# Rotating k head by head, and preparing a new pair's low value weights ahead of the root on GpSimd

## The edit

The swap of k on ScalarE is cut into four copies of 64x256 instead of two of 64x512, first both halves of head 0, then of head 1, with a signal for each head. GpSimd rotates k in four operations of 128x256 instead of two of 128x512, product and sum of one head and then of the other. TensorE waits for the second head of `kr` only ahead of its scores, which adds a wait in each unit. In the fourth step of a pair GpSimd makes the next pair's low value and gate weights before the root instead of after it. q's swap and rotation keep their form; their helpers are written out.

```diff
--- before.py
+++ after.py
@@ -300,7 +300,7 @@
                 def project_k(n):
                     p, b = divmod(n, B)
                     after(pe, ve_kcos, n)
-                    after(pe, ac_swk, n)
+                    after(pe, ac_swk, 2 * n)
                     if b == 0:
                         pe.wait_ge(w_k, p + 1)
                     project(ps_k, n, b, 2)
@@ -334,8 +334,8 @@
                 def scores(u):
                     after(pe, ve_wt, 2 * u)
                     pe.wait_ge(po_qr, u + 1)
-                    pe.wait_ge(po_kr, u + 1)
                     for h in range(2):
+                        pe.wait_ge(po_kr, 2 * u + h + 1)
                         a = h * T
                         pe.matmul(ps_aw[:, h, 0:T], kr[:, a:a + P], qr[:, a:a + T], start=True, stop=True)
                         pe.matmul(ps_aw[:, h, T:T + P], kr[:, a + P:a + T], qr[:, a + P:a + T], start=True, stop=True).then_inc(pe_a, 1)
@@ -470,7 +470,7 @@
                     pe.wait_ge(t_x1Ts, b + 1)
                     if b == 0 and tt == 0:
                         pe.wait_ge(ve_kcos, UNITS)
-                        pe.wait_ge(ac_swk, UNITS)
+                        pe.wait_ge(ac_swk, 2 * UNITS)
                         pe.wait_ge(ve_cum, UNITS)
                     if b > 0:
                         pe.wait_ge(t_max, TT * b)
@@ -626,17 +626,20 @@
                 def copy(o, i):
                     return act.activation(o, i, ACT.Copy)
 
-                def swap(n, src, dst, done, ready, used):
-                    act.wait_ge(ready, n + 1)
-                    after(act, used, n)
-                    copy(dst[0:64, :], src[64:128, :])
-                    copy(dst[64:128, :], src[0:64, :]).then_inc(done, 1)
-
                 def swap_q(n):
-                    swap(n, ps_q, swq, ac_swq, ve_qcos, po_qsin)
+                    act.wait_ge(ve_qcos, n + 1)
+                    after(act, po_qsin, n)
+                    copy(swq[0:64, :], ps_q[64:128, :])
+                    copy(swq[64:128, :], ps_q[0:64, :]).then_inc(ac_swq, 1)
 
                 def swap_k(n):
-                    swap(n, ps_k, swk, ac_swk, ve_kcos, po_ksin)
+
+                    act.wait_ge(ve_kcos, n + 1)
+                    after(act, po_ksin, 2 * n)
+                    for h in range(2):
+                        c = slice(h * T, (h + 1) * T)
+                        copy(swk[0:64, c], ps_k[64:128, c])
+                        copy(swk[64:128, c], ps_k[0:64, c]).then_inc(ac_swk, 1)
 
                 def exp_slots(n):
                     b = n % B
@@ -892,7 +895,7 @@
 
                 def times_cos(n, src, dst, ready, used, done):
                     ve.wait_ge(ready, n + 1)
-                    after(ve, used, n)
+                    after(ve, used, 2 * n if used is po_kr else n)
                     ve.tensor_tensor(heads(dst[:, :]), heads(src), cos2, ALU.mult).then_inc(done, 1)
 
                 def causal_scores(u):
@@ -1272,13 +1275,10 @@
                 def heads(a):
                     return a.rearrange("p (h t) -> p h t", h=2)
 
-                def times_sin(n, src, dst, ready, used, done):
-                    po.wait_ge(ready, n + 1)
-                    after(po, used, n)
-                    po.tensor_tensor(heads(dst[:, :]), heads(src[:, :]), sin2, ALU.mult).then_inc(done, 1)
-
                 def q_times_sin(n):
-                    times_sin(n, swq, qsin, ac_swq, po_qr, po_qsin)
+                    po.wait_ge(ac_swq, n + 1)
+                    after(po, po_qr, n)
+                    po.tensor_tensor(heads(qsin[:, :]), heads(swq[:, :]), sin2, ALU.mult).then_inc(po_qsin, 1)
 
                 def rotate_q(n):
                     po.wait_ge(ve_qcos, n + 1)
@@ -1287,11 +1287,16 @@
                     po.tensor_tensor(qr[:, :], qcos[:, :], qsin[:, :], ALU.add).then_inc(po_qr, 1)
 
                 def rotate_k(n):
-                    times_sin(n, swk, ksin, ac_swk, po_kr, po_ksin)
-                    po.wait_ge(ve_kcos, n + 1)
-                    po.wait_ge(po_ksin, n + 1)
-                    after(po, pe_a, 2 * n)
-                    po.tensor_tensor(kr[:, :], kcos[:, :], ksin[:, :], ALU.add).then_inc(po_kr, 1)
+
+                    for h in range(2):
+                        c = slice(h * T, (h + 1) * T)
+                        po.wait_ge(ac_swk, 2 * n + h + 1)
+                        after(po, po_kr, 2 * (n - 1) + h + 1)
+                        po.tensor_tensor(ksin[:, c], swk[:, c], sin, ALU.mult).then_inc(po_ksin, 1)
+                        po.wait_ge(ve_kcos, n + 1)
+                        po.wait_ge(po_ksin, 2 * n + h + 1)
+                        after(po, pe_a, 2 * (n - 1) + h + 1)
+                        po.tensor_tensor(kr[:, c], kcos[:, c], ksin[:, c], ALU.add).then_inc(po_kr, 1)
 
                 def inverse_root(u):
                     po.wait_ge(ve_ss, u + 1)
@@ -1333,11 +1338,11 @@
                             po.tensor_tensor(s1[q:q + 32, t], s1_raw[q:q + 32, t], s1[q:q + 32, t].bitcast(F32), ALU.subtract).then_inc(s1_ok, 1)
                             po.wait_ge(s1_ok, 3 + i)
                     else:
+                        if b == 3 and p + 1 < PAIRS:
+                            low_vg(p + 1)
                         inverse_root(u - 1)
                     if u == LAST - 1:
                         root(0, var1, root1, t_var1, t_root1)
-                    if b == 3 and p + 1 < PAIRS:
-                        low_vg(p + 1)
                     if b == 1:
                         low_wo(p)
                     q_times_sin(u + 1)
```

## The computation

```python
q = (hs @ Wq.T).reshape(B, T, H, DK)
k = (hs @ Wk.T).reshape(B, T, H, DK)
q = _rope(q, cos, sin)      # [x1*cos - x2*sin, x2*cos + x1*sin]
k = _rope(k, cos, sin)
v = (hs @ Wv.T).reshape(B, T, H, DV)
s = clip(hs @ Ws1.T @ Ws2.T + bs2, -32, 32)
z = cumlogsumexp(s, axis=2); es = exp(s); enz = exp(-z)
A = where(mask, q @ k.T * DK ** -0.5, 0)
ok = enz * (A @ es)
W2 = where(mask, (softmax(ok) * enz) @ es.T, 0)
o = W2 @ v
o_n = o * rsqrt(mean(o * o) + EPS) * g_norm_weight
x = layernorm(x + (o_n * silu(hs @ Wg.T)) @ Wo.T)
...
```

## The kernel as it stood

| what | value |
|---|---|
| median time; the profiled execution's own time; its span | 528.65 us; 528.4 us; 526.5 us |
| busy share of the span: TensorE, VectorE, ScalarE, GpSimd | 96%, 79%, 60%, 51% |
| 112 to 216 us: TensorE, VectorE, ScalarE, GpSimd busy, of 104 us; granted clock | 103.92, 85.55, 66.81, 61.35 us; 1.00 |
| all of TensorE's waits for GpSimd's `kr` (by the waits) | 1.1 us, 2 times |
| all of VectorE's waits for GpSimd's `rstd` | 0.7 us, 2 times |
| GpSimd's waits for ScalarE's swap; for VectorE's `ss` | 69.1 us, 46 times; 86.7 us, 31 times |
| ScalarE copy, 128x256 from PSUM (`val`), mean | 385 ns |
| GpSimd, 128x512, sine product and sum of k, mean | 1289 and 1280 ns |
| start of the first score matmul (L340) in three steps, b = 2, 3, 0 | 205.96, 218.99, 232.28 us |
| from the start of the turn (L418) to that of the next projection (L285), same three steps | 0.36, 0.72, 0.36 us |

### One profiled run, no edit

How to read it: one execution, slowest core, us unless ns; L and a number is a source line. 1 busy time by engine, 2 the same in 40 slices (tenths; PEclk the granted TensorE clock), 3 DMA queues, 4 the chain that set the end, 5 groups by cost and what they waited for, 6 DMA issues and landing times.

```text
span 526.5 us, 11181 instructions
## 1 busy us (share of the span) xinstructions
PE 506.5 (96%) x3730; PEld 440.7 (84%) x3730; DVE 415.9 (79%) x876; ACT 318.2 (60%) x909; POOL 268.7 (51%) x216
## 2 busy tenths in 40 slices
PE   5789999999999999999999999999999998999996
PEld 5668888888888888888888888888888876889895
DVE  3778888888888888888888888888888889767675
ACT  4555756575657565756575657566656564536533
POOL 2445664566456655765575557555755474112011
PEclk9899999999999999999999999999999999999999
DMA  8184020002000200020002000200000020000001
GB/s 293 62 334 172 1 86 2 21 1 87 2 21 2 85 1 21 2 87 1 21 2 86 2 22 1 85 2 21 2 1 2 0 82 2 0 1 21 22 1 41
DMA packets 5736, 22.35 MB, mean 42 GB/s; under 512 B 560, under 2 KB 1840, under 8 KB 4144
## 3 DMA queue, kind: packets, MB, share of 16 engines
q1 hardware_dynamic: 5680, 21.64, 11.5%
HBM read 20.59 MB, written 1.05 MB: 41 GB/s over the span
## 4 chain that ended last, share of the span: by engine, by line
PE 78%; DVE 2%; issue 1%; POOL 1%; ACT 1%; POOLq 0%; ACTq 0%; DVEq 0%
PE ps L285 45%; PE ps L340 5%; PE ps L351 3%; PE ps L418 2%; PE ps L410 2%; PE ps L409 2%; PE ps L341 2%; PE ps L385 2%; PE ps L480 2%; PE ps L503 2%; PE ps L375 1%; PE ps L400 1%; PE ps L386 1%; PE ps L369 1%; PE ps L353 1%
## 5 line engine op out<-in xcount | busy, mean ns | idle before, releaser
L1278 POOL TENSOR_TENSOR rot<-rot,con 128x512 f32<-128x512 f32 x64 | 82.5, 1289 | 71.7 <-ACT rot L627 69.1
L627 ACT ACTIVATE rot<-ps 64x512 f32<-64x512 f32 x128 | 75.9, 593 | 47.4 <-DVE rot L896 45.9
L285 PE MATMUL ps<-xh,wh 128*128 128x256 f32 x256 | 79.1, 309 | 6.2 <-DVE wl L984 6.2
L1299 POOL TENSOR_TENSOR rstd<-ss,con 128x4 f32<-128x4 f32 x32 | 33.3, 1042 | 86.7 <-DVE ss L958 86.7
L285 PE MATMUL ps<-xh,wl 128*128 128x256 f32 x256 | 73.5, 287 | 0.0
L285 PE MATMUL ps<-xl,wh 128*128 128x256 f32 x256 | 73.4, 287 | 0.0
L285 PEld LDWEIGHTS ps<-xh,wh 128*128 128x128 f32 x256 | 49.9, 195 | 11.6 <-issue 11.5
L927 DVE RECIPROCAL enzT<-cum 128x256 f32<-128x256 f32 x32 | 56.1, 1753 | 1.1
L685 ACT ACTIVATE sq<-ps 128x256 f32<-128x256 f32 x64 | 21.1, 383 | 58.2 <-PE ps L410 58.2
L285 PE MATMUL ps<-wh,xh 128*128 128x512 f32 x128 | 55.4, 433 | 0.2
L285 PE MATMUL ps<-wh,xl 128*128 128x512 f32 x128 | 50.5, 395 | 0.0
(11 more groups left out here) (145 smaller groups left out, 1459.8 us busy)
## 6 DMA issues: line engine op xcount, KB each, us to landing
wraw<-w_pairs SPq DMA_DIRECT2D x7, 1088.0 KB, 4.9
woraw<-wo_pairs SPq DMA_DIRECT2D x8, 256.0 KB, 2.6
ctxf<-ctx_feat SPq DMA_DIRECT2D x1, 2048.0 KB, 9.2
ctxt<-ctx_tok SPq DMA_DIRECT2D x1, 2048.0 KB, 13.7
acc<-x_tok SPq DMA_DIRECT2D x1, 1024.0 KB, 9.0
w1raw<-w SPq DMA_DIRECT2D x1, 1024.0 KB, 15.7
rot<-w SPq DMA_DIRECT2D x1, 1024.0 KB, 4.8
ctxf<-x_feat SPq DMA_DIRECT2D x1, 768.0 KB, 7.1
```

Source lines behind the costliest of these rows:

```text
L285: mm = pe.matmul(o, a, b, start=first and n == 0, stop=last and n == len(ops) - 1)
L627: return act.activation(o, i, ACT.Copy)
L1278: po.tensor_tensor(heads(dst[:, :]), heads(src[:, :]), sin2, ALU.mult).then_inc(done, 1)
L1299: po.tensor_tensor(rstd[:, :], ss[:, :], con[:, C_HALF:C_HALF + 4], ALU.pow).then_inc(po_rstd, 1)
```

## Measured

Faster: a run takes 0.85% less time than it did.

The kernel takes 524.03 us (median of 5 runs, 522.37 to 525.36) against 528.49 us before (528.34 to 529.04): ratio 0.9915, 95% interval 0.989 to 0.9941. The profiled execution took 524.03 us, its span is 522.2 us. The times after are spread over 3 us and go with the granted clock of TensorE over the whole span: 522.37 us at 1.000, 523.48 at 0.997 of full speed, and 524.03, 525.33 and 525.36 at 0.991 to 0.992. Two runs of the kernel before, timed beside the experiments, were at 1.000 as well and took 527.57 and 527.76 us, so at an equal clock the gain is 5.2 to 5.4 us, from the one run after that had it.

What follows compares the result with a forecast made beforehand. TensorE bounds the pair loop (busy 103.92 of 104 us). Gains of 2.5 to 4.6 us, less perhaps 1, and 1.5 to 2.5 us sum to about -4.2 us: 524.5 us predicted, range 522.3 to 527.6.

Steps and rivals of the forecast that it cites:

- that gap of 0.08 to 0.15 us a step: Before the first score matmul, all 31 steps: k's first head ready sooner gains 2.5 to 4.6 us in all.
- one more wait on TensorE: Between the two heads' scores: the added wait takes perhaps 1 us off the gain.
- ScalarE and GpSimd pay 0.35 and 0.4 us a step: k's swap and rotation in smaller operations: about 0.35 us more on ScalarE and 0.4 on GpSimd, both in idle time.
- The feared path: Longer ScalarE stretch pushes slot exponentials behind DVE's running sum; with the late root, 0.1 us a step or more, 532 us.
- the weights ahead of the root: Seven times, before TensorE's value projection: low value weights made in GpSimd's 2.04 us idle time gain 1.5 to 2.5 us.
- the root moves back by 0.4 to 0.5 us: After the moved weights: root and gated outputs come later, outputs to about 224.9, only just meeting the turn at 225.02.

## Afterwards

### Why the prediction was right, and which terms were not

The kernel went from 528.49 to 524.03 us; 524.5 us was forecast. **The cause of the gain is that TensorE no longer waits, in every step, for the whole rotated k before the first head's scores.** With head-by-head rotation alone, and GpSimd's order as before, the kernel took 523.12 us against 528.31. With the whole change and the one wait for the second head put back ahead of the first head, it took 529.14 us.

1. *The forecast: the score matmul starts 0.14 us behind GpSimd's sum; that gap of 0.08 to 0.15 us a step can be won, 2.5 to 4.6 us in 31 steps.* The mechanism is right and the size was too low. Three steps of a pair went from 12.95, 12.94 and 13.03 us to 12.80 each, which is 0.15, 0.14 and 0.23 us, and the fourth gained 0.15 us with the head-by-head rotation alone. Over the 29 steps from unit 2 to unit 31 that rotation alone takes away 4.97 us (378.96 to 373.99). The 0.15 us has two parts: the first score matmul starts 0.08 us sooner behind the last output pair, and the second head's scores follow 0.66 us behind the first's instead of 0.73. The 0.07 us of the second part was hidden in the duration of the first pair, listed with 0.67 us before and 0.60 after, and the low end of the forecast left it out. The third step gives more because k's sum came latest there: the next unit's first score matmul started 0.39 us behind the last output pair's listing, where 0.22 us is the pace without a wait. The forecast took every step for equal to the one it had read. (It also gives 205.77 as the time at which TensorE would have been free; its own pace of 0.22 us gives 205.66 + 0.22 = 205.88, and nothing in the sum hangs on it.)

2. *The forecast: one more wait on TensorE costs perhaps 1 us.* This size had no row behind it, and the wait cost nothing to be seen: the first head's last score matmuls start at 204.81 and the second head's first at 205.03, and before the change the same distance was 206.47 to 206.69.

3. *The forecast: ScalarE and GpSimd pay 0.35 and 0.4 us a step in idle time.* This held. ScalarE's four copies take 1.56 us where two took 1.20, and GpSimd's four operations 3.14 us (201.44 to 204.58 in one step) where two took 2.70 (203.12 to 205.82), and the step still got shorter. The feared path by which a longer ScalarE stretch delays VectorE's running sum did not open: over the whole kernel that sum waited 0.2 us for the slot exponentials.

4. *The forecast: the weights ahead of the root are worth another 1.5 to 2.5 us.* This term failed in the sum, though not by itself. With the new order alone the kernel took 526.98 us against 528.31 (ratio 0.9963 to 0.9981), the fourth step 12.94 us instead of 13.17: 0.23 us seven times, 1.6 us. On top of the head-by-head rotation it gave nothing: the fourth step is 13.02 us without it and 13.05 with it, and the kernel took 523.12 us (522.46 to 523.37) without and 524.03 (522.37 to 525.36) with it. The wait for the weights did vanish (the projection follows the turn by 0.35 us instead of 0.72), and one of 0.28 us took its place 0.8 us earlier.

   GpSimd's 2.40 us subtract now runs when VectorE comes to its 64x128 subtract of the slot weights. That takes 0.77 us instead of 0.29 and ends 0.15 us behind GpSimd's; q's cosine product, ScalarE's swap and the slot projection follow, 0.42 us behind the transpose instead of 0.14.

   With the new order alone the same two operations overlap less: relative to the step's first score matmul GpSimd's ended 0.17 us sooner, because there TensorE waits for k. The delay then fits the slack: the swap of q ended at 225.33, and the slot projection would have started at 225.39 at the undisturbed 0.14 us behind the transpose. With the head-by-head rotation TensorE runs further ahead of GpSimd and the slack is gone: the swap ended at 222.88, 0.17 us behind the 222.71 at which the slot projection would have started.

   With the whole change and VectorE's subtract moved to an idle place one step earlier, the fourth step fell from 13.05 to 12.87 us and the kernel from 524.03 to 521.64 us. So the lost term is shown, not argued.

   The step of the prediction that failed was to follow the moved operation only to the wait it had ended, and not to ask what else runs beside it in its new place. The Trainium skill, in "SBUF — State Buffer", section "Who interferes with whom", says that a VectorE instruction with two SBUF inputs contends with a GpSimd instruction that reads SBUF, that the lock on the shared ports is exclusive, and that the order of issue decides who blocks. The runs agree: VectorE's subtract came second and ended 0.15 us after GpSimd's in all seven such steps of both kernels, whatever its listed time (0.41 to 0.90 us after the whole change, 0.34 to 0.64 with the new order alone).

5. *The forecast: the root moves back by 0.4 to 0.5 us and the gated outputs only just meet the turn.* The move of the root held. In the changed kernel itself the turn came later for the reason above and hid it: the outputs ended at 223.03, 0.38 us ahead of it. With the slot weights out of the way they ended 0.10 us ahead. So the late root cost TensorE nothing. The 0.07 us that the fourth step there is still longer than the others arises later: the second value projection starts 0.25 us behind VectorE's gate (223.81 to 224.06), in that kernel's other steps 0.18 (211.01 to 211.19). Its only wait that the other steps lack is the second one for the new weights; no run takes that wait away, so the cause is not shown.

6. *Not in the prediction: the opening.* The profiled execution loses 0.63 us ahead of unit 2. In the very first unit the second head's scores wait 1.52 us for GpSimd, whose 0.72 us sum took 2.05 us beside VectorE's 2.17 us subtract of the inputs, and the granted clock was at half (1.2 GHz) from about 18.4 to 25.2 us, after TensorE had been busy for 0.57 us of the 2 us from 15 to 17; before it was so from 19.0 to 22.4 us. The start to unit 2 took 48.94 to 51.92 us in six profiles. With the head-by-head rotation alone it took 48.94 us and with the whole change and the slot weights moved 49.04, both less than the 49.11 us before, so the loss does not come with every execution of the new rotation; what of it belongs to the change was not settled. The spread of the times after, 3 us, goes with the granted clock of the runs (522.37 us at 1.000, 525.36 at 0.991); that this clock is lost in the opening was read in one execution alone.

That the total came so close is in part luck. With the middles of its own ranges the forecast adds up to 3.5 - 1 + 2 = 4.5 us of gain (it says 4.2), and the profiles show 5.0 us won in the loop and 0.6 lost ahead of it, 4.4 in all. But the terms differ from that: the head-by-head gain was 1.4 us larger than its middle, the cost of 1 us did not come, the 2 us of the new order did not add to the rest, and the 0.6 us in the opening were not foreseen. The errors balanced. The main mechanism, the earlier first head, was right by itself.

### What to carry to other kernels

When an engine is listed as busy nearly all the time, measure the distance between the starts of its instructions around a dependency and compare it with the same pair where nothing is waited for; 0.15 to 0.23 us a step of hidden waiting was 1% of this kernel. Releasing the first half of a producer's work paid here although the whole took longer, because the second half was ready 0.45 us before it was needed. When an operation of GpSimd moves into VectorE's time, look for operations of VectorE with two inputs in SBUF in the new place. And gains of two parts of a change need not add when both draw on the same slack.

### What the runs showed of the hardware

- A VectorE operation held up by GpSimd is listed as a longer duration, not as idle time: the subtract of 64x128, both inputs in SBUF, has a median of 0.290 us over its 8 places before and 0.894 us after, 0.290 us again once it is moved. Where it met GpSimd's 128x1024 subtract in a fourth step, it ended 0.15 us behind it every time, seven times after the change and seven with the new order alone, however long it had overlapped. GpSimd's sum in the first unit took 2.05 us instead of 0.72 beside VectorE's subtract of the inputs, which had started before it.
- VectorE's cosine product of 128x512, which reads one input from PSUM, was not held up: 0.68 to 0.69 us in all 64 places after the change, also where GpSimd was at work (223.33 beside GpSimd's product from 222.96).
- GpSimd's product, sum or subtract on 128 partitions of float32 takes 0.73 us at 256 columns, 1.29 at 512 and 2.39 at 1024. An estimate from the three: 2.15 ns a column and about 0.2 us for each operation.
- ScalarE's copy from PSUM of 64x256 takes 0.378 us and of 64x512 0.592: halving the width takes off 36%.
